# A graph network's first edge stage: GpSimd's gathers and scatters written out in another order

**Profile.** The page is one execution under the profiler, slowest core; times in us unless marked ns, Lnnn a source line. Parts: engine busy times, 40 slices in busy tenths (PEclk is TensorE's granted clock), DMA queues, the critical chain, the costliest instruction groups (busy, mean ns, idle before and its releaser), DMA issues. The chain is left out here.

```text
span 2078.4 us, 32965 instructions
## 1 busy us (share of the span) xinstructions
PE 1430.1 (69%) x7262; PEld 1096.2 (53%) x7262; DVE 1062.7 (51%) x4111; ACT 677.6 (33%) x1671; POOL 1573.3 (76%) x1387
## 2 busy tenths in 40 slices
PE   2876666776666179999598888887798898861000
PEld 1655555555555145665376565565687787751000
DVE  3455555455554189999454444343222222212999
ACT  1222222222222059999432222221111111112665
POOL 4488888888887579998577787777777787764666
PEclk9999655555555589999798898887768768865555
DMA  8744444444443256666366555554454545423776
GB/s 317 229 96 95 95 85 96 91 94 95 96 95 65 17 183 228 228 227 213 122 179 148 134 143 131 136 140 99 91 106 102 106 96 116 84 33 73 236 236 213
DMA packets 195305, 278.89 MB, mean 134 GB/s; under 512 B 81798, under 2 KB 119686, under 8 KB 195246
## 3 DMA queue, kind: packets, MB, share of 16 engines
q1 hardware_dynamic: 119982, 229.88, 34.4%
q0 software_dynamic: 75264, 48.33, 18.1%
HBM read 162.03 MB, written 116.05 MB: 134 GB/s over the span
## 5 line engine op out<-in xcount | busy, mean ns | idle before, releaser
L337 POOL DMA_INDIRECT agg<-e_tot,e_scatter_idx x196 | 315.2, 1608 | 110.6 <-issue 58.8
L911 POOL DMA_INDIRECT agg<-e_tot,e_scatter_idx x196 | 313.7, 1600 | 78.4 <-issue 57.3
L323 POOL DMA_INDIRECT e_xs<-in_x,e_gather_idx x196 | 218.8, 1117 | 75.0 <-issue 58.9
L505 PE MATMUL e_ps_pre<-layer_w_e,e_eaT 97*128 97x96 f32 x392 | 129.3, 434 | 204.1 <-ACT e_h L470 177.6
L899 POOL DMA_INDIRECT e_h_src<-h,e_gather_idx x196 | 195.3, 996 | 60.5 <-issue 53.8
L899 POOL DMA_INDIRECT e_h_dst<-h,e_gather_idx x196 | 187.7, 958 | 59.8 <-issue 53.4
L505 PEld LDWEIGHTS e_ps_pre<-layer_w_e,e_eaT 97*128 97x128 f32 x392 | 105.0, 328 | 218.1 <-ACT e_h L470 165.2
L522 PEld LDWEIGHTS e_ps_tot<-e_msg,e_same_dst 128*128 128x128 f32 x784 | 171.0, 330 | 75.3 <-issue 71.6
L522 PE MATMUL e_ps_tot<-e_msg,e_same_dst 128*128 128x96 f32 x784 | 182.5, 428 | 3.4 <-DVE e_same_dst L411 3.4
L420 DVE COPY e_scatter_idx<-all_scatter_row 128x4 int32 (+1 forms) x49 | 8.3, 170 | 291.0 <-DMA agg<-e_tot,e_scatter_idx 291.0
L1238 POOL TENSOR_TENSOR f_y<-f_y,f_agg 128x384 f32<-128x384 f32 x98 | 108.8, 1110 | 62.7 <-DVE f_agg L1282 40.9
(11 more groups left out here) (148 smaller groups left out, 3579.4 us busy)
## 6 DMA issues: line engine op xcount, KB each, us to landing
e_dst_row<-in_dst_row SPq DMA_DIRECT2D x98, 256.0 KB, 3.3
agg<-n_zero SPq DMA_DIRECT2D x49, 388.0 KB, 3.1
f_agg<-agg SPq DMA_DIRECT2D x49, 388.0 KB, 3.3
agg<-e_zero SPq DMA_DIRECT2D x36, 524.0 KB, 9.1
all_x<-in_x SPq DMA_DIRECT2D x49, 384.0 KB, 3.4
n_agg<-agg SPq DMA_DIRECT2D x98, 192.0 KB, 2.5
h<-n_h SPq DMA_DIRECT2D x98, 192.0 KB, 1.9
e_node_in<-h SPq DMA_DIRECT2D x98, 192.0 KB, 4.0
```

Source lines behind the costliest of these rows:

```text
L323: pool.indirect_dma_start(out=xs[:, s, j, :], out_offset=None, in_=xrows, in_offset=bass.IndirectOffsetOnAxis(ap=gidx[:, s, j:j + 1], axis ...
L337: pool.indirect_dma_start(out=aggrows, out_offset=bass.IndirectOffsetOnAxis(ap=sidx[:, t.slot(6), j:j + 1], axis=0), in_=tot[:, t.slot(6), ...
L505: T.matmul(ps_pre[s][:, j, :], eaT[:, s, j * P:(j + 1) * P], k.w_e0[:, :], start=True, stop=False)
L911: pool.indirect_dma_start(out=aggrows, out_offset=bass.IndirectOffsetOnAxis(ap=sidx[:, t.slot(4), j:j + 1], axis=0), in_=tot[:, t.slot(4), ...
```

**Timings so far.**

| | us |
|---|---|
| median of 3 runs | 2080.17 |
| profiled execution, its time | 2080.47 |
| profiled execution, its span | 2078.4 |
| GpSimd busy, whole span | 1573.3 (76%) |
| TensorE busy (matmul) | 1430.1 (69%) |
| VectorE busy | 1062.7 (51%) |
| ScalarE busy | 677.6 (33%) |
| first edge stage: scatters of line 337, busy | 315.2 in 196, mean 1.608 |
| first edge stage: gathers of line 323, busy | 218.8 in 196, mean 1.117; least 0.939, median 1.019 |
| second edge stage: gathers of line 899, medians | 1.001 (source) and 0.952 (destination) |

**Reference program.**

```python
h = jnp.maximum(_layernorm(x), 0.0)
# layer 0
ea = edge_attr_96 @ W_edge.T + b_edge
msg = relu(h[src] + ea)
aggr = segment_sum(msg, dst, num_segments=50000)
h = (1.0 + eps) * h + aggr
x = x + (relu(h @ W1.T + b1) @ W2.T + b2)
# layer 1
h = jnp.maximum(_layernorm(x), 0.0)
node_feat = mlp_bn(h, W_node); edge_feat = mlp_bn(edge_attr_4, W_edge1)
message = mlp_bn(concatenate([h[src], h[dst], edge_feat], axis=1), W_msg)
out = x + segment_sum(message, dst) + node_feat      # mlp_bn: batch norm over all rows behind a relu
```

**Change tried.**

- GpSimd's program of the first edge stage is written out. 44 gathers come first, then the remaining 152 are spread over the first 88 of the 98 scatter pairs (the order of issue is given by `gathers_before`); the last 10 pairs have none between them. Before, 24 gathers came first, then two behind each scatter pair.
- The ring of gathered groups (`xs`) has 8 places instead of 4, and the loops of this stage are unrolled by 8.
- Gathers and scatters read their row numbers straight from `src_row` and `scatter_row`; VectorE's copies of them, and its wait for landed scatters ahead of one, are gone.
- On SyncE's queue the zeroing moves ahead: 36 writes are issued by the end of step 2 instead of step 4, and the loads of steps 3 and on come behind them.
- In both edge stages the compare that makes `same_dst` also accumulates its row sums into a tile that nobody reads.

```diff
+XS = 8
+GATHERS_FIRST, PAIRS_LAST = 44, 10
+
+def gathers_before(pair):
+    rest, over = ET - GATHERS_FIRST, ET // 2 - PAIRS_LAST
+    return min(ET, GATHERS_FIRST + -(-pair * rest // over))
...
-        xs = ph.sb("xs", [P, 4, G, C])
+        xs = ph.sb("xs", [P, XS, G, C])
+        same = ph.sb("same_count", [P, 2, G])
...
-            run_steps(eng, EG, LAG, step, 4)
+            run_steps(eng, EG, LAG, step, XS)
...
                 step(Step(0, 0, 4, EG))
-                zeros(4, 8)
+                zeros(4, 12)
                 step(Step(0, 1, 4, EG))
-                for t in range(2, 6):
-                    zeros(8 + (t - 2) * (ZN - 8) // 4, 8 + (t - 1) * (ZN - 8) // 4)
-                    step(Step(t // 4, t % 4, 4, EG))
-                for t in range(6, 8):
+                zeros(12, 22)
+                step(Step(0, 2, 4, EG))
+                zeros(22, ZN)
+                for t in range(3, 8):
                     step(Step(t // 4, t % 4, 4, EG))
...
+                def gather(i):
+                    g, j, s = i // G, i % G, i // G % XS
+                    if j == 0 and g >= XS:
+                        pool.wait_ge(h_made, ago(g, XS))
+                        settle_waits(pool, k.pool_mark)
+                    pool.indirect_dma_start(out=xs[:, s, j, :], out_offset=None, in_=xrows,
+                                            in_offset=bass.IndirectOffsetOnAxis(ap=k.src_row[:, i:i + 1], axis=0)).then_inc(xs_in[s], 16)
+
+                def scatter_pair(p):
+                    g, s = p // 2, p // 2 % 2
+                    if p % 2 == 0:
+                        pool.wait_ge(tot_out, done(g))
+                        pool.wait_ge(srow_made, done(g))
+                    if p == 0:
+                        pool.wait_ge(agg0_zeroed, 16 * ZN)
+                    else:
                         for u in range(2):
+                            pool.wait_ge(scattered[u], 16 * p)
+                    settle_waits(pool, k.pool_mark)
+                    for u in range(2):
+                        j = p % 2 * 2 + u
+                        pool.indirect_dma_start(out=aggrows, out_offset=bass.IndirectOffsetOnAxis(ap=k.scatter_row[:, g * G + j:g * G + j + 1], axis=0),
+                                                in_=tot[:, s, j, :], in_offset=None, compute_op=ALU.add).then_inc(scattered[u], 16)
+
+                pool.wait_ge(rows_made, 3)
+                settle_waits(pool, k.pool_mark)
+                gathered = 0
+                for p in range(ET // 2):
+                    while gathered < gathers_before(p):
+                        gather(gathered)
+                        gathered += 1
+                    scatter_pair(p)
...
-                            last = V.tensor_scalar(S[:, s, j, :], pair, k.dst_f[:, span(g * G + j, 1)], None, ALU.is_equal)
+                            last = V.tensor_scalar(S[:, s, j, :], pair, k.dst_f[:, span(g * G + j, 1)], 0.0, ALU.is_equal, ALU.add, accum_out=same[:, s, j:j + 1])
...
-                    if t.live(5):
-                        g, s = t.group(5), t.slot(5)
-                        dve.wait_ge(srow_made, done(g))
-                        if t.again(5):
-                            for u in range(2):
-                                dve.wait_ge(scattered[u], pairs_landed(g - 1))
-                        settle_waits(dve, k.dve_mark)
-                        V.tensor_copy(sidx[:, s, :], k.scatter_row[:, tiles(g)]).then_inc(sidx_made, 1)
...
```

More of the change, by code:

```diff
@@ L210, in edge_phase_0 @@
         shift = ph.sb("shift", [P, 2, G])
-        srci = ph.sb("src_i", [P, ET], INT32)
-        dsti = ph.sb("dst_i", [P, ET], INT32)
         lo = ph.sb("lo", [P, ET], INT32)
-        hi = ph.sb("hi", [P, ET], INT32)
         dump = ph.sb("dump_less_row", [P, ET])
@@ L217, in edge_phase_0 @@
         dumpf = ph.sb("dump_f", [P, G])
-        gidx = ph.sb("gather_idx", [P, 4, G], INT32)
-        sidx = ph.sb("scatter_idx", [P, 2, G], INT32)
         zero = ph.sb("zero", [P, ZW])
@@ L229, in edge_phase_0 @@
         ea_in, ea4_in, dr_in, x_in = (ph.sems(n) for n in ("ea_in", "ea4_in", "dr_in", "x_in"))
-        xs_in, scattered = ph.sems("xs_in", 4), ph.sems("scattered")
-        gidx_made = ph.count("gidx_made")
+        xs_in, scattered = ph.sems("xs_in", XS), ph.sems("scattered")
         bn_made, halves_made, dif2_made, var_made = (ph.count(n) for n in ("bn_made", "halves_made", "dif2_made", "var_made"))
@@ L235, in edge_phase_0 @@
         S_made, earlier_made, dup_made = ph.count("S_made"), ph.count("earlier_made"), ph.count("dup_made")
-        shift_made, srow_made, sidx_made = ph.count("shift_made"), ph.count("srow_made"), ph.count("sidx_made")
+        shift_made, srow_made = ph.count("shift_made"), ph.count("srow_made")
         pre_made, ef_made, tot_made = ph.count("pre_made"), ph.count("ef_made"), ph.count("tot_made")
@@ L258, in zeros @@
                         sp.dma_start(flat[:, bass.ds(i * ZW, ZW)], zero[:, :]).then_inc(agg0_zeroed, 16)
-                sp.dma_start(srci[:, :], d["src_col"]).then_inc(idx_in, 16)
-                sp.dma_start(dsti[:, :], d["dst_col"]).then_inc(idx_in, 16)
+                sp.dma_start(k.src_row[:, :], d["src_col"]).then_inc(idx_in, 16)
+                sp.dma_start(k.dst_row[:, :], d["dst_col"]).then_inc(idx_in, 16)
                 sp.dma_start(k.one_eps[:, :], d["eps"].broadcast_to([P, 1])).then_inc(idx_in, 16)
@@ L334, in scatter @@
                         for u in range(2):
[L335 to L347, removed]
@@ L349, in _ @@
-                steps(pool, step)
+                            pool.wait_ge(scattered[u], 16 * p)
[4 more added lines that the diff above has]
+                                                in_=tot[:, s, j, :], in_offset=None, compute_op=ALU.add).then_inc(scattered[u], 16)
@@ L357, in _ @@
                 dve.wait_ge(idx_in, 16 * 3)
[L359 to L367, removed]
+                V.tensor_scalar(lo[:, :], k.src_row[:, :], P - 1, None, ALU.bitwise_and).then_inc(rows_made, 1)
+                dve.wait_ge(rows_made, 1)
+                V.tensor_scalar(k.src_row[:, :], k.src_row[:, :], 7, None, ALU.logical_shift_right).then_inc(rows_made, 1)
+                dve.wait_ge(rows_made, 2)
+                V.scalar_tensor_tensor(k.src_row[:, :], lo[:, :], float(TILES), k.src_row[:, :], ALU.mult, ALU.add).then_inc(rows_made, 1)
+                V.tensor_copy(k.dst_f[:, :], k.dst_row[:, :])
+                dve.wait_ge(rows_made, 3)
+                V.tensor_scalar(lo[:, :], k.dst_row[:, :], P - 1, None, ALU.bitwise_and).then_inc(rows_made, 1)
+                dve.wait_ge(rows_made, 4)
+                V.tensor_scalar(k.dst_row[:, :], k.dst_row[:, :], 7, None, ALU.logical_shift_right).then_inc(rows_made, 1)
+                dve.wait_ge(rows_made, 5)
+                V.scalar_tensor_tensor(k.dst_row[:, :], lo[:, :], float(TILES), k.dst_row[:, :], ALU.mult, ALU.add).then_inc(rows_made, 1)
                 dve.wait_ge(masks_made, 5)
                 V.tensor_copy(dumpf[:, :], dumpi[:, :]).then_inc(rows_made, 1)
-                dve.wait_ge(rows_made, n + 1)
+                dve.wait_ge(rows_made, 7)
                 V.tensor_tensor(dump[:, :].rearrange("p (g j) -> p g j", j=G),
@@ L375, in _ @@
                 V.memset(k.ln_eps[:, :], LN_EPS).then_inc(rows_made, 1)
-                dve.wait_ge(rows_made, n + 3)
+                dve.wait_ge(rows_made, 9)
                 def step(t):
-                    if t.live(-1):
-                        V.tensor_copy(gidx[:, t.slot(-1, 4), :], k.src_row[:, tiles(t.group(-1))]).then_inc(gidx_made, 1)
                     if t.live(3):
@@ L397, in step @@
                         dve.wait_ge(x_in[s], landed(t.turn(2)))
-                        dve.wait_ge(xs_in[t.slot(2, 4)], 16 * G * (t.turn(2, 4) + 1))
+                        dve.wait_ge(xs_in[t.slot(2, XS)], 16 * G * (t.turn(2, XS) + 1))
                         for j in range(G):
-                            V.bn_stats(bn[:, s, j, :, :], xs[:, t.slot(2, 4), j, :])
+                            V.bn_stats(bn[:, s, j, :, :], xs[:, t.slot(2, XS), j, :])
                         for j in range(2 * G):
@@ L447, in step @@
                         V.tensor_tensor(k.scatter_row[:, tiles(g)], shift[:, s, :], k.dst_row[:, tiles(g)], ALU.add).then_inc(srow_made, 1)
-                V.tensor_copy(gidx[:, 0, :], k.src_row[:, tiles(0)]).then_inc(gidx_made, 1)
                 steps(dve, step)
@@ L469, in step @@
                         for j in range(G):
-                            last = A.activation(h[:, s, j, :], xs[:, t.slot(3, 4), j, :], ACT.Relu, bias=nb[:, s, j:j + 1], scale=rs[:, s, j:j + 1])
+                            last = A.activation(h[:, s, j, :], xs[:, t.slot(3, XS), j, :], ACT.Relu, bias=nb[:, s, j:j + 1], scale=rs[:, s, j:j + 1])
                         last.then_inc(h_made, 1)
```

**After the run.** Change in run time: +3.2%.

The changed kernel takes 2148.19 us (median of 3 runs, 2142.70 to 2153.16) against 2080.17: a ratio of 1.032, interval 1.029 to 1.035. It is 68 us slower. The profiled execution took 2153.16 us, its span is 2151.6.

What follows compares the result with a forecast made beforehand. GpSimd was taken to bound both edge stages: first scatter at 85 plus 615 gives 700 against 725, 25 us less, and the second stage gives 0 to 3. Forecast 2054 us, 8 times in 10 between 2041 and 2068.

Steps and rivals of the forecast that it cites:

- The first scatter 10 us later, at 85: Start of first edge stage: later edge-feature loads, TensorE's work and gathers 41 to 44 put the first scatter at 85.
- The compare with an accumulated output no longer holds up a gather: First edge stage, VectorE's same-destination compare: accumulating, it stops stretching a gather from about 0.97 to 1.50 us; cycle 6.4, not 6.7.
- A cycle with two gathers takes 6.4 us, one with a single gather 6.05; 615 us from the first scatter to the end: First edge stage, GpSimd: 64 cycles at 6.4, 24 at 6.05 and 10 at 6.0 make 615 us, against 650.
- Node stage unchanged: Node stage, between the two edge stages: the prediction named no change and gave it no term.
- Second edge stage 0 to 3 us less: Second edge stage: also bound by GpSimd, but its gathers show no such delay, so it gives 0 to 3 us.
- The way to the other side that I named: First edge stage: compare still delays gathers, one-gather cycles 6.4, pairs 642 us, first scatter 90, kernel 2087 us; slower given 0.07.

**Why the prediction was wrong.**

I forecast 2054 us, 26 faster; measured were 2148, 68 slower. The cause is twofold. In the first edge stage SyncE's loads came to fall on the landing of a scatter pair once in each of 32 of the 49 groups: with these loads moved just behind the landing before, and nothing else changed, the last scatter came at 713.3 us instead of 760.6 and the kernel took 2103.0 us instead of 2148.2. In the node stage the longer program left GpSimd and VectorE in the slower of two lasting orders: a single fill of 1.0 us on GpSimd, between two parts of its loop there, brought the stage from 311.5 to 284.8 us, and unrolling the first stage of the kernel before by 8 instead of 4 brought its node stage from 279.1 to 310.9.

- **The first scatter 10 us later, at 85.** Right: 84.3. Four gathers ahead of it wait for ScalarE, the first of them 18.5 us.
- **The compare with an accumulated output no longer holds up a gather.** Right: the greatest gather took 1.15 us instead of 1.80, the mean 0.989 instead of 1.117, while the compare itself went from 0.34 to 0.47 us in the median. The Trainium skill, "SBUF — State Buffer", section "Who interferes with whom", says that `tensor_scalar` can take the port pair that VectorE shares with GpSimd, but not in the form that also writes out its accumulator, and that the loser is blocked outright; the traces agree in that a gather took 1.50 us beside the plain compare and 0.96 beside the accumulating one.
- **A cycle with two gathers takes 6.4 us, one with a single gather 6.05; 615 us from the first scatter to the end.** This step failed. Both lengths occur in mid-stage, but in 32 of the groups one of the two cycles took 7.5 to 9.1 us, and from the first scatter to the last one's start it was 676 us. I took the landing time of a pair as fixed, from the end of the stage, where nothing is loaded: there a scatter lands 3.2 us behind its issue, and the next pair starts 2.5 us behind the scatter's end. In mid-stage 832 KB of loads were issued from 310.76 to 312.11 us, around a pair's second scatter at 311.35; it landed 5.2 us behind its issue, and the next pair started 4.5 us behind its end. The loads' phase was the larger part of the 61 us, but not all of it: with the loads moved it was still 629 us, as the single-gather cycles took 6.44 us in the mean instead of 6.05 and those with two 6.54 instead of 6.4. With 24 gathers ahead and two behind each pair, as before the change, and the rest as changed, it was 628. The two runs differ in where the loads stand too, but neither shows a gain from the long lead between the first scatter and the last.
- **VectorE's removed wait.** It was not in my sum at all, and it is one of two parts that the collision needs. My reading, argued from the program and not measured by itself, is that this wait and the gathers' short lead each tied part of VectorE's work, and with it part of the loads, to GpSimd's rhythm. With the change both ties were gone. What the trace does show is that all loads of a step then went out in one burst some 8 to 10 us behind ScalarE's copy of totals (302.08 against 310.27 to 312.11), which waits for a landing, and so met a later landing again and again. With VectorE's wait put back the last scatter came at 712.3 us, with 24 gathers ahead instead of 44 at 709.3. With only the wait loosened, in the kernel before, it came at 698.9, 25 us better than before, and the kernel took 2060.1 us against 2086.5.
- **Node stage unchanged.** This step failed too: the sum has no term for that stage, which puts its change at nothing. It cost 32 of the 73 us by which the two profiled executions differ.
- **Second edge stage 0 to 3 us less.** It took 3.6 us more; no run tells why.
- **The way to the other side that I named** (compare still in the way, single-gather cycles of 6.4, 2087 us) was not what happened: the compare was out of the way. Its 6.4 for a single gather was nearer than my 6.05, though.

The profile's own label misleads in one place: 88.5 us of GpSimd's idle time are booked on ScalarE's copy of totals. Copy and scatter wait for the same landing and the copy ends last. With the loads moved, the copy kept its place in ScalarE's program and only 19.1 us were booked on it.

TensorE's clock is not the cause. The changed kernel was granted 0.60 in its first 760 us; the same kernel with a fill of 1.3 us at group 12 of the node stage was granted 0.98 there, and their last scatters came at 760.6 and 761.0 us. In the node stage the kernel before and the changed one were both granted 0.96, and it took 279 and 311 us.

What stays open is how the program's length decides the order in the node stage. In the kernel before, the sum that starts 0.4 us late does so at 774.21 us, inside the first turn of GpSimd's loop. This row of its DMA queues, for the two microseconds from 774 on, shows two transfers of instructions:

```profile
q14 instruction: 2, 0.02, 2.8%
```

The Trainium skill, "Runtime: NRT & Kernel Launch", section "Instruction fetch mechanics", says that a taken branch to a place outside the window that is held forces a fetch and so a stall. The trace does not bear it out for this late start: in finer stretches these two transfers lie at 775.0 to 775.2 us, 0.8 us behind it, the one before them at about 771.1, and none from 772 to 775. No run here shows why the sum was late, nor why it is not in the longer program.

**What to carry to other kernels.**

Where one engine waits for a DMA to land in every cycle, ask which event starts the bulk loads, and whether they meet that landing: a wait that looks useless may be what keeps them apart (though the same wait, loosened in the kernel before, gained 26 us), and moving the loads from 8.7 to 1.2 us behind the copy they now follow gained 45 us here. When waits are removed or leads made longer, check what each load now hangs on. And look at stages that the change does not touch: where two engines contend, a stage can have two lasting orders, 2.6 and 3.0 us per group here, so compare stage by stage before crediting a difference to the change.

**What the runs showed of the hardware.**

- The same loop of the node stage ran in two lasting orders, 279 or 311 us for 98 groups, and a fill of 1.0 us of GpSimd's turned the slow one into the fast one for the rest of the stage. A fill of 1.3 us in the part that is written out held for only two groups.
- In the slow order GpSimd's subtraction takes 0.83 us and VectorE's operation on 4 elements beside it 0.65 to 0.75; in the fast one they take 1.09 and 0.42. Whoever comes second waits, and the loss is smaller when it is GpSimd.
- An indirect scatter of 128 rows landed 3.2 us behind its issue when no bulk load was issued near it, and 5.2 us behind it with 832 KB of loads issued from 0.6 us ahead of it to 0.8 us behind. The pair's cycle was then 8.05 us. With the last load of the same burst issued 0.9 us ahead of the second scatter, a cycle with two gathers behind the pair took 6.43 us.
- The compare of 256 int32 elements took 0.34 us without the accumulated output and held up a gather by 0.5; with it 0.47 us and no delay.
